# A feed-forward with its norms folded into the weights and its activations turned by DMA

## The diff under test

Each stage's weight and bias row are centred over the output features (their row mean is taken off), so that the product's mean over the features is zero, and the statistics need only the variance. The gain of the norm before a stage is multiplied into its weight and the shift goes into its bias row through PE. ScalarE makes the centring and the high parts of the weights, VectorE the means and the low parts; the identity and the sum of the paths are added by PE. GpSimd multiplies the paths by the phase factor. The sine's argument is brought into range by one Abs on ScalarE in place of two operations on VectorE. The normalised unit is split while it still lies as tokens by features, and its high and low part are each turned by two DMA transposes of two tiles (512 of the part's 1024 columns), every half on a semaphore of its own. Each batch entry has its own pair of PSUM banks and its own turned tiles; there are two buffers of parts. The units are unrolled.

The added lines that carry this (removed lines and smaller ones are left out):

```diff
+            def turn(u):
+                st, b = stage_of(u)
+                for half in range(2):
+                    t = slice(2 * half, 2 * half + 2)
+                    for src, dst, sem in ((xn_hi, fT_hi, s_xh), (xn_lo, fT_lo, s_xl)):
+                        sp.wait_ge(sem, TB * u + 2 * half + 2)
+                        sp.dma_start_transpose(dst[:, b, t, :, :].rearrange("p t c q -> p (t c) q"),
+                                               src[u % 2][:, t, :].rearrange("p t d -> p (t d)")
+                                               ).then_inc(s_fT[b][half], 16)
+            sp.wait_ge(s_rlo, 4)
+            sp.wait_ge(s_wlo2, 4 * KT)
+            for u in range(B):
+                turn(u)
             sp.dma_start(wq1[:], A["wqkv1"]).then_inc(s_wq1, 16)
             sp.dma_start(wo1[:], A["wout1"]).then_inc(s_wq1, 16)
             sp.dma_start(boutb[:], bass.AP(tensor=A["rows"].tensor, offset=R_BOUT * D, ap=[[0, P], [1, D]])
                          ).then_inc(s_bout, 16)
+            for u in range(B, 3 * B):
+                turn(u)
...
+            g.memset(quarter[:, 0:1], PI_ / 2).then_inc(s_quarter, 1)
+            g.memset(quarter[:, 1:2], -0.25).then_inc(s_quarter, 1)
             ln1.gpsimd(g, 0)
             ln1.gpsimd(g, 1)
+            g.wait_ge(s_path, 32)
+            g.wait_ge(s_ph, 4)
+            g.tensor_tensor(brows[0:1, LE:, :], brows[0:1, LE:, :], turnm[0:1, :, :], ALU.mult).then_inc(s_pathm, 1)
+            for l in range(LE):
+                for p_ in range(PWN):
+                    pw = path[:, l, p_, :, :]
+                    g.tensor_tensor(pw, pw, turnm[:, l * PWN + p_, :].unsqueeze(1).broadcast_to([P, KT, D]), ALU.mult
+                                    ).then_inc(s_pathm, 1)
+            for b in range(B):
+                g.wait_ge(s_hhi, KT * b + 1)
+                g.tensor_tensor(hT_lo[:, 0, b * S:(b + 1) * S], sigm[:, 0, b * S:(b + 1) * S],
+                                hT_hi[:, 0, b * S:(b + 1) * S], ALU.subtract).then_inc(s_hlo, 1)
+
             g.wait_ge(s_gate2, 16)
             g.wait_ge(s_rows2, 32)
...
+            for u in range(NU):
+                st, b = stage_of(u)
+                tiles = slice(b * TB, (b + 1) * TB)
+                g.wait_ge(s_ve, u + 1)
                 g.tensor_tensor(rstd[:, tiles], vareps[:, tiles], mhalf[:, tiles], ALU.pow).then_inc(s_rs, 1)
...
+                act.activation(th, th, ACT.Abs, bias=quarter[:, 1:2]).then_inc(s_wrap, 1)
+
+            def weight(i):
+
+                w, ps = wst[i % 2], w_bank(i)
+                act.wait_ge(s_wmm, i + 1)
+                if i > 1:
+                    act.wait_ge(s_wlo2, KT * (i - 1))
+                    act.wait_ge(s_rmm, i - 1)
+                for c in range(KT):
+                    act.activation(w[:, c, :], ps[:, c * D:(c + 1) * D], ACT.Copy, accum_out=wsum[:, i, c:c + 1]
+                                   ).then_inc(s_wf, 1)
+                act.wait_ge(s_wmean, i + 1)
+                for c in range(KT):
+                    act.activation(w[:, c, :], w[:, c, :], ACT.Identity, bias=wmean[:, i, c:c + 1]).then_inc(s_wc, 1)
+                for c in range(KT):
+                    act.wait_ge(s_wc, KT * i + c + 1)
+                    gain = WS if i == 0 else gcols[:, gain_col(i) + c:gain_col(i) + c + 1]
+                    act.activation(wst_hi[:, i, c, :], w[:, c, :], ACT.Copy, scale=gain).then_inc(s_whi2, 1)
+
+            def bias_row(i):
+                ps = w_bank(i)[0:1, 0:D]
+                act.wait_ge(s_rmm, i + 1)
+                if i:
+                    act.wait_ge(s_rlo, i)
+                act.activation(wrow[:], ps, ACT.Copy, accum_out=rsum[:, i:i + 1]).then_inc(s_rf, 1)
+                act.wait_ge(s_rmean, i + 1)
+                act.activation(wrow[:], wrow[:], ACT.Identity, bias=rmean[:, i:i + 1]).then_inc(s_rc, 1)
+                act.wait_ge(s_rc, i + 1)
+                act.activation(brow_hi[:, i, :], wrow[:], ACT.Copy, scale=WS).then_inc(s_rhi, 1)
             z_act(0)
             ln1.scalar(act, 1)
+            weight(0)
+            z_act(1)
+            weight(1)
+            bias_row(0)
+            z_act(2)
+            weight(2)
+            bias_row(1)
+            z_act(3)
+            weight(3)
+            bias_row(2)
+            bias_row(3)
             act.preload_act_table(ACT.Sin)
 
             def sine(b):
+                act.wait_ge(s_wrap, b + 1)
+                act.activation(tanh[:, :, b * S:(b + 1) * S], tanh[:, :, b * S:(b + 1) * S], ACT.Sin, scale=-PI_,
+                               bias=quarter[:, 0:1]).then_inc(s_sin, 1)
 
             def sine_hi(b):
...
+            for u in range(3 * B):
+                st, b = stage_of(u)
+                act.wait_ge(s_rs, u + 1)
+                if u > 1:
+                    before = u - 2
+                    for half in range(2):
+                        act.wait_ge(s_fT[before % B][half], 32 * (before // B + 1))
                 for t in range(TB):
...
+            def stage_w(i):
+
+                l = i // 2
+                ps = w_bank(i)
+                if i > 1:
+                    pe.wait_ge(s_rf, i - 1)
+                if i % 2 == 0:
+                    pe.wait_ge(s_ent[l], 32)
+                else:
+                    pe.wait_ge(s_pathm, 1 + PWN * (l + 1))
+                    pe.wait_ge(s_gcols, 3)
+                for c in range(KT):
+                    out = ps[:, c * D:(c + 1) * D]
+                    if i % 2 == 0:
+                        for kc in range(EC):
+                            pe.matmul(out, entwT[l][:, kc, c * P:(c + 1) * P], entpw[l][:, kc, :], start=(kc == 0),
+                                      stop=False, skip_group_check=True)
+                    else:
+                        for p_ in range(PWN):
+                            pe.matmul(out, ident2[:, :], path[:, l, p_, c, :], start=(p_ == 0), stop=False,
+                                      skip_group_check=True)
+                    ins = pe.matmul(out[:, c * P:(c + 1) * P], ident[:, :], ident[:, :], start=False, stop=True,
+                                    skip_group_check=True)
                 ins.then_inc(s_wmm, 1)
+
+            def stage_row(i):
+
+                l = i // 2
+                out = w_bank(i)[0:1, 0:D]
+                pe.wait_ge(s_wc, KT * (i + 1))
+                terms = []
+                if i % 2 == 0:
+                    terms += [(cols[:, C_ENTB + l * EC + kc:C_ENTB + l * EC + kc + 1], entpw[l][:, kc, :])
+                              for kc in range(EC)]
+                    terms.append((ident[0:1, 0:1], brows[0:1, l, :]))
+                else:
+                    terms += [(ident2[0:1, 0:1], brows[0:1, LE + l * PWN + p_, :]) for p_ in range(PWN)]
+                if i:
+                    shift = C_LN + LN_OF[i] + LE * KT
+                    terms += [(cols[:, shift + c:shift + c + 1], wst[i % 2][:, c, :]) for c in range(KT)]
+                for n, (a, w) in enumerate(terms):
+                    ins = pe.matmul(out, a, w, start=(n == 0), stop=(n == len(terms) - 1))
+                ins.then_inc(s_rmm, 1)
+            stage_w(0)
             ln1.tensor(pe, 0)
             pe.wait_ge(s_alo, 1)
             z(0)
             ln1.tensor(pe, 1)
+            z(1)
+            stage_w(1)
+            pe.wait_ge(s_path, 32)
+            stage_row(0)
+            z(2)
+            stage_w(2)
+            stage_row(1)
+            z(3)
+            stage_w(3)
+            stage_row(2)
+            stage_row(3)
             pe.wait_ge(s_act2, 4 + 4 * B)
...
+            for u in range(NU):
+                st, b = stage_of(u)
+                if st == 0:
+                    pe.wait_ge(s_hlo, b + 1)
+                    pe.wait_ge(s_hlo1, b + 1)
+                    if b == 0:
+                        pe.wait_ge(s_wlo2, 4 * KT)
+                        pe.wait_ge(s_rlo, 4)
                 for t in range(TB):
+                    if st and t % 2 == 0:
+                        pe.wait_ge(s_fT[b][t // 2], 32 * st)
                     tok = b * S + t * P
                     terms = []
                     for c in range(KT):
+                        if st == 0:
+                            hh, hl = hT_hi[:, c, tok:tok + P], hT_lo[:, c, tok:tok + P]
+                        else:
+                            hh, hl = fT_hi[:, b, t, c, :], fT_lo[:, b, t, c, :]
+                        wh, wl = wst_hi[:, st, c, :], wst_lo[:, st, c, :]
                         terms += [(hh, wh), (hh, wl), (hl, wh)]
+                    terms += [(ones16[:, :], br[:, st, :]) for br in (brow_hi, brow_lo)]
                     for i, (a, w) in enumerate(terms):
+                        ins = pe.matmul(stage_bank(b, t), a, w, start=(i == 0), stop=(i == len(terms) - 1))
                     ins.then_inc(s_mm, 1)
+            ln2.tensor(pe, 0)
...
+            def weight_mean(i):
+                v.wait_ge(s_wf, KT * (i + 1))
```

(165 more changed lines are left out.)

241 lines of the change are left out of this document (48 added, 193 removed).

## The program it belongs to

```python
def _layer_norm(x, g, b):
    m = jnp.mean(x, axis=-1, keepdims=True)
    v = jnp.mean(jnp.square(x - m), axis=-1, keepdims=True)
    return (x - m) * jax.lax.rsqrt(v + EPS) * g + b

# first layer's feed-forward, D = 256, L = 2, two paths
amp = jax.nn.sigmoid(x @ amp_w + amp_b)
ph = jnp.tanh(x @ ph_w + ph_b) * math.pi
h = (jnp.cos(ph) + jnp.sin(ph)) * amp
for l in range(L):
    e = h @ ent_w[l] + ent_b[l]
    ent = e @ ent_pw[l] + ent_pb[l]
    h = _layer_norm(h + ent, ln3_g[l], ln3_b[l])
    t = jnp.einsum('bsd,pdf->pbsf', h, path_w[l]) + path_b[l][:, None, None, :]
    mod = jnp.cos(phase[l]) + jnp.sin(phase[l])
    interf = jnp.sum(t * mod[:, None, None, :], axis=0)
    h = _layer_norm(h + interf, ln4_g[l], ln4_b[l])

# the whole: two layers, x is (4, 512, 256)
h = _layernorm(x) * (1 + ca) + sa
x = x + ga * attention0(h)          # 16 heads of 128, causal, with a linear bias
h = _layernorm(x) * (1 + cb) + sb
x = x + gb * ffn0(h)                # the feed-forward above
...                                 # the second layer: attention, gated feed-forward
```

## Where the time went without the edit

| | us |
|---|---|
| median of 3 runs | 1014.81 |
| lowest and highest | 1009.68, 1014.92 |
| the profiled execution | 1012.59 |
| its span | 1010.8 |
| PE busy in the span | 918.7 |
| VectorE (DVE) busy | 793.3 |
| ScalarE (ACT) busy | 599.6 |
| GpSimd (POOL) busy | 684.5 |

### Profiler output for the unedited kernel

How to read it: one execution, slowest core, us unless ns; L and a number is a source line. 1 busy time by engine, 2 the same in 40 slices (tenths; PEclk the granted TensorE clock), 3 DMA queues, 4 the chain that set the end, 5 groups by cost and what they waited for, 6 DMA issues and landing times. The chain is left out here.

```text
span 1010.8 us, 18009 instructions
## 1 busy us (share of the span) xinstructions
PE 918.7 (91%) x5617; PEld 541.4 (54%) x5617; DVE 793.3 (78%) x1846; ACT 599.6 (59%) x1367; POOL 684.5 (68%) x815
## 2 busy tenths in 40 slices
PE   7989999999999999999999957688994979969998
PEld 4655555556555566555555534355662545634555
DVE  6878999988889988888887878997889945583222
ACT  4788777787777777677776733354454444424221
POOL 2678888989888899888987842894545523555231
PEclk9999999999999999999999978898996999979999
DMA  9546564344444344434446433001000000000001
GB/s 349 147 119 139 136 143 84 67 74 79 80 79 79 75 74 80 70 71 78 79 96 143 74 60 146 0 1 69 0 0 1 1 1 1 0 21 1 22 21 42
DMA packets 180852, 70.78 MB, mean 70 GB/s; under 512 B 173315, under 2 KB 173477, under 8 KB 179750
## 3 DMA queue, kind: packets, MB, share of 16 engines
q1 hardware_dynamic: 180774, 69.83, 31.0%
HBM read 25.74 MB, written 2.11 MB: 28 GB/s over the span
## 5 line engine op out<-in xcount | busy, mean ns | idle before, releaser
L713 POOL TENSOR_TENSOR parts<-prob,parts 128x512 f16<-128x512 f32 (+3 forms) x256 | 247.5, 986 | 15.0 <-ACT parts L779 5.0
L707 POOL TENSOR_SCALAR prob<-prob,sinv 128x512 f32<-128x512 f32 (+3 forms) x256 | 158.5, 619 | 76.5 <-DVE sinv L968 58.0
L788 ACT ACTIVATE prob<-prob,smin 128x512 f32<-128x512 f32 (+3 forms) x256 | 140.5, 550 | 54.1 <-DVE smin L959 54.1
L779 ACT ACTIVATE parts<-prob 128x512 f16<-128x512 f32 (+3 forms) x256 | 120.1, 469 | 59.9 <-POOL prob L707 47.4
L959 DVE CUSTOM_DVE_ANT_0 prob<-bank,alibi 128x512 f32<-128x512 f32 (+3 forms) x256 | 111.2, 487 | 15.6 <-PE bank L99 10.2
L1156 PE MATMUL bank<-turned,v_hi 128*128 128x128 f16 (+3 forms) x512 | 104.0, 303 | 10.9 <-DMA turned<-parts 10.8
L99 PE MATMUL bank<-hT_hi,wqk_hi 128*128 128x512 f16 x256 | 97.8, 382 | 0.4 <-DVE hT_lo L500 0.2
L99 PE MATMUL bank<-hT_lo,wqk_hi 128*128 128x512 f16 x256 | 97.6, 381 | 0.0
L99 PE MATMUL bank<-hT_hi,wqk_lo 128*128 128x512 f16 x256 | 97.5, 381 | 0.0
L888 DVE SCALAR_TENSOR_TENSOR q_lo<-bank,bcol,q_hi 128x512 f16<-128x512 f32 x64 | 47.9, 748 | 48.4 <-ACT q_hi L756 48.1
L929 DVE TENSOR_SCALAR onehot<-idx,entry,lutb 128x1072 f16<-128x1072 f16 x120 | 82.5, 729 | 0.1
(11 more groups left out here) (263 smaller groups left out, 2500.0 us busy)
## 6 DMA issues: line engine op xcount, KB each, us to landing
stage<-in_wqk SPq DMA_DIRECT2D x8, 512.0 KB, 4.1
turned<-parts SPq DMA_TRANSPOSE x256, 2.9
idx<-in_idx SPq DMA_DIRECT2D x1, 2144.0 KB, 14.1
stage<-in_wv SPq DMA_DIRECT2D x4, 512.0 KB, 6.1
stage<-in_wo SPq DMA_DIRECT2D x4, 512.0 KB, 4.1
gate<-gate_rows SPq DMA_DIRECT2D x4, 512.0 KB, 5.2
entwT<-in_entwT SPq DMA_DIRECT2D x2, 1024.0 KB, 7.4
entpw<-in_entpw SPq DMA_DIRECT2D x2, 1024.0 KB, 9.7
```

The lines of the kernel that those rows point to most:

```text
L707: g.tensor_scalar(part, part, sinv[:, t:t + 1], PS, ALU.mult, ALU.mult).then_inc(s_norm, 1)
L713: g.tensor_tensor(prob_part(1, t), prob[:, SOFF[t]:SOFF[t] + (t + 1) * P], prob_part(0, t), ALU.subtract).then_inc(s_plo0, 1)
L779: act.activation(prob_part(0, t), prob[:, SOFF[t]:SOFF[t] + (t + 1) * P], ACT.Copy).then_inc(s_phi0, 1)
L788: act.activation(part, part, ACT.Exp, bias=smin[:, t:t + 1], scale=-1.0, accum_out=ssum[:, t:t + 1]).then_inc(s_exp, 1)
```

## A guess before measuring

SyncE's issue of 48 transposes was taken to set the feed-forward's pace. With a longer set-up the next norm came 9 to 10 us later, about 2 us came back: 1014.8 + 7, about 1021 us, between 1007 and 1037.

## Timing with the edit

Change in run time: +2.5%.

The changed kernel took 1040.1 us (median of 4 runs, 1035.49 to 1042.53) against 1014.87 us of the kernel before: the ratio is 1.0251, with a 95% interval from 1.0214 to 1.0288. That is slower by 25 us. The profiled execution took 1037.72 us with a span of 1035.9 us, and its mean granted clock of PE was 0.936 where it was 0.964.

What follows compares the result with a forecast made beforehand.

Steps and rivals of the forecast that it cites:

- the set-up: First layer's feed-forward before the units: entangling product moved ahead, more ScalarE passes; first statistics near 697 us, against 685.72.
- the loop: First layer's feed-forward, sixteen units: 75 us from the first statistics' power to the next norm, which starts near 778 us.
- PE at 3.4 to 4 us per unit, and SyncE setting the pace with a stream of about 64 us: Feed-forward units: four transposes issue in 5.1 us, above PE's work; twelve units 61 us, plus 3 us for a load.
- GpSimd's gate products ahead of the first power: Start of the feed-forward's units: GpSimd does the first power only behind the gate products, near 703 us.
- About 2 us come back: Behind the next norm: about 2 us regained, since two gated sums have left VectorE.
- The rival that was named: Feed-forward set-up: passes overlap PE's products, gate products run quicker, power starts near 692, about 1008 us; faster overall 0.22.

## Afterwards

### Why the prediction was right or wrong

Forecast were 1021 us, between 1007 and 1037; the measured 1040.1 us lie above the range. Slower was the likelier way of the forecast and came true, and the set-up held in kind; the loop was mis-sized.

**The main cause.** The change costs 25 us, a ratio of 1.0251. About 13 us are a longer set-up: 88.2 instead of 75.0 us from the start of the feed-forward's block to the first unit's statistics. About 12 us are a loop of 94.8 instead of 83.2 us, although PE has fewer instructions in it (485 instead of 544) and VectorE, ScalarE and GpSimd are busy for less time. The loop is lost to PE's clock. It fell to half where PE stood idle, 8.69 us ahead of the first unit and 4.04 us in the middle for a DMA transpose, and at half clock a unit took PE 7.7 us instead of 4.32. SyncE's issue of 48 transposes, 5.25 us per unit, has its part in this: it is slower than PE at full clock, so PE comes to wait for it, and the clock falls again. With PE kept busy ahead of the units by 38 more matmuls the kernel took 1028.7 us; with 24 transposes of twice the columns instead of 48, 1024.0; with both of these and the next weights loaded earlier, 1018.1. So of the 2.5% that were lost 0.6% are left (0.3 to 1.0%), though the set-up is as long as it was (88.2 us).

**PE at 3.4 to 4 us per unit, and SyncE setting the pace with a stream of about 64 us: the step that failed.** The forecast put 75 us from the first statistics' power to the next norm; it took 89.2 us (705.47 to 794.65), and these 14 us are most of the miss. The cost per transpose was right: 1.26 us were read from the attention and 1.27 us measured, 1.31 from start to start. The stream took 77.2 us and not 64, because SyncE stood waiting 11.0 us for low parts that waited for PE. The forecast took PE at 3.4 to 4 us per unit. At full clock it was 4.32, and in 47 of the loop's 94.8 us the clock was half and a unit took 7.7 us, more than SyncE's 5.25. A loop at SyncE's pace would take some 80.6 us from the first statistics, 75.0 from the power, by the measured issue times: the forecast's figure. It was nearly reached, 81.4 us, once PE was kept busy ahead of the units and the loads were moved. PE's clock stood in no term of the sum, though the profile before had shown it at half in this block, at the start of its loop and again behind it while PE was busy 6.85 of 18 us:

```profile
686.00:692.00 6.00, 4.01 (x19) 2.19 (x20) 4.59 (x22) 2.57 (x6) 3.04 (x5) 0.68 0.75 272
692.00:698.00 6.00, 6.00 (x38) 3.71 (x37) 2.96 (x10) 2.56 (x5) 1.16 (x1) 0.75 0.04 14
...
767.00:785.00 18.00, 6.85 (x23) 4.07 (x24) 17.02 (x46) 6.17 (x12) 9.97 (x9) 0.50 0.00 1
```

The change was bound to make PE idle: ahead of the units while ScalarE finishes the weights, and in the loop while it waits for SyncE. The kernel before had only some 6.8 us at half clock at the start of its loop (from the first two rows); from 696 to 760 us PE was busy 62.47 of 64 us at a clock of 1.00.

**A pace that is slower than PE is paid for twice.** That is what the forecast's plain sum could not hold. With the first idle time filled and the loads moved, the clock still fell, behind a wait of 1.92 us for a transpose; with 24 transposes and nothing else changed, it fell only ahead of the units in the profiled execution. Fewer transposes are no full cure: with 24 of them, PE kept busy and the loads moved, the clock of the profiled execution fell behind a wait of 2.40 us for the first transpose, and stayed at half for 23.9 us. The Trainium skill, "TensorE: Matmul & The Clock Gate", section "HAM oscillation — how this bites in real kernels", describes a kernel whose PE waits for a DMA in every step and starts the next step at the lower clock. The trace agrees in kind: waits of 2.03, 2.22 and 4.04 us for transposes each stood at the start of a stretch at 0.50.

**The set-up: right in mechanism, its parts mis-sized.** Forecast was that the second entangling product moves ahead of the last input product and that ScalarE's passes and round trips follow: first statistics 11 us later. Measured were 13.2 us from the block's start. The forecast took the product at about 10 us; its matmuls took 7.24 us here (two groups of 3.62 us, from 660.54 us), and 7.07 in the kernel before (from 662.66 us). With 14 of the product's 16 matmuls left out, the set-up was 8.8 us shorter and the kernel took 1031.2 us, an interval that still overlaps the changed kernel's. The other 4.4 us are by the timeline mostly ahead of the last tanh. From the block's start the last tanh came 11.5 us later than before (675.28 against 662.86 us), 2.7 more than the 8.8, and from the last tanh to the first statistics it took 24.6 us instead of 22.9. What holds these two shares was not tested.

**GpSimd's gate products ahead of the first power: right.** They were forecast to put the first power near 703 us; it came at 705.47, with the block starting 0.9 us later, and 2.9 us after its statistics were ready. They took 6.0 us together instead of the 10 us of before; VectorE was busy 3.69 of 6.1 us beside them, where it had been busy 9.90 of 10.1.

**"About 2 us come back" behind the loop: wrong, but small.** From the next norm's first statistics to the end 241.9 us became 241.3.

**The rival that was named** (ScalarE's passes overlap PE's products and the gate products run quicker, 1008 us) was not the one that mattered: the gate products were quicker, and the set-up was still 13.2 us longer. The strongest rival was on the slower side, PE at half clock, and it was missing.

### What to carry to other kernels

Where work moves off PE, ask what PE's clock will do, not only what PE's queue will hold: look up in the traces at hand where an idle PE was followed by half clock, and see whether the unit at half clock (7.7 us here, 4.32 at full) is longer than everything else in the loop. Count the instructions that a DMA queue's engine has to issue per unit of work: here a transpose cost 1.23 to 1.27 us of SyncE with 512 columns as with 1024, so splitting it for an earlier start doubled the one resource that was short. When weights are prepared in a chain that hops between engines, see what independent work stands behind them in each engine's order; a 7 us product put ahead of the last input product delayed all that followed.

### What the runs showed of the hardware that was not expected

- The issue of a DMA transpose took SyncE 1.27 us for 512 columns of 128 partitions and 1.23 us for 1024; to landing it took 2.5 and 3.2 us.
- The clock fell behind quite short waits: 1.86, 1.92, 2.03, 2.22 and 2.40 us for a transpose each stood at the start of a stretch at half clock of 17 to 44 us. A wait of 0.86 us was not followed by one.
- The granted clock stayed at half for 37.5 us in the changed kernel and for 44.4 us with the extra matmuls, though PE was busy 23.2 of the last 23.2 us of the one and 43.88 of 44.4 us of the other. Work at half clock did not soon bring the full clock back. The Trainium skill, "TensorE: Matmul & The Clock Gate", warns in its section "Seeing it yourself" that the recorded clock events were observed to be unreliable and the clock's monitor was seen stuck at a low ratio for more than 50 us, and says to cross-check. Here the pace of the products confirms them, 3.85 us for two tiles at 0.50 and 2.16 at full clock.
- The length of such a stretch varied where PE's instructions were the same: with only the loads moved, the first one ended at 709.6 us instead of 723.
- The times scatter with the granted clock. With 24 transposes alone, ten runs took 1016.0 to 1031.8 us; the three shortest had a mean granted clock of 0.954 to 0.959, the three longest 0.939 to 0.947. With PE kept busy and the loads moved as well, seven runs of 1015.5 to 1023.7 us had 0.957 to 0.962 and three of 1026.1 to 1028.9 us 0.947 to 0.951. In which part of the kernel the clock differed is known for the one profiled execution of each kernel only.
